# Adjacency marks held as fp32 in two PSUM banks instead of f16 in SBUF

## What was changed

The marks of one tile are written as fp32 to a PSUM tensor of two banks (1024 elements per partition); the running sum and the product read them there. The second operand of the running sum, earlier the marks again, is now a zero broadcast along the row. The product still writes f16 ranks to the SBUF tile, and takes over the wait for the transposes of the chunk before; the compare waits for the product of the tile before it instead. The experts' outputs go to the two halves of the same PSUM tensor.

```diff
--- before.py
+++ after.py
@@ -101,6 +101,7 @@
         running = shared[:, 1, :].rearrange("p (t n) -> p t n", t=CT)
         rank_t = (shared[:, 2, :], sb("rank_t", [P, NB * CH], f16)[:, :])
         wanted = sb("wanted", [P, SG], f16)
+        nought = sb("nought", [P, 1], f32)
         found = sb("found", [P, CT, SG], u32)
         valid = sb("valid", [P, CT, SG], f32)
         floor = sb("floor", [P, 2, CT], f32)
@@ -212,7 +213,8 @@
         pairs_in = near[:, :, :, :].rearrange("p a b c -> p (a b c)")[:, 0:GB * QT * 2 * C].rearrange("p (g t c) -> p g t c", g=GB, t=QT)
 
         bank = [ctx.enter_context(nc.psum_tensor(f"slot{i}", [P, CH], f32)) for i in range(NRING)]
-        rk_ps = [ctx.enter_context(nc.psum_tensor(f"rk_ps{i}", [P, CH], f32)) for i in range(2)]
+        marks = ctx.enter_context(nc.psum_tensor("marks", [P, N], f32))
+        rk_ps = [marks[:, i * CH:(i + 1) * CH] for i in range(2)]
         fin_ps = ctx.enter_context(nc.psum_tensor("fin_ps", [P, CH], f32))
         y_ps = rk_ps
 
@@ -227,6 +229,7 @@
         s_member = sem("member_done")
         s_running = sem("running_count_done")
         s_ranked = sem("ranks_done")
+        s_nought = sem("nought_ready")
         s_top = sem("top_chain")
         s_rows = sem("rows_chain")
         s_row = sem("neighbour_rows_ready")
@@ -770,20 +773,21 @@
         def _(dve):
             def make_member(k, i):
                 dve.wait_ge(s_adj[i], 16 * (k + 1))
-                wait(dve, s_turned[i], 16 * k)
-                dve.tensor_scalar(member[:, i, :], adj_in[:, i, :], 0.0, None, ALU.not_equal).then_inc(s_member, 1)
+                wait(dve, s_ranked, CT * k + i)
+                dve.tensor_scalar(marks[:, :], adj_in[:, i, :], 0.0, None, ALU.not_equal).then_inc(s_member, 1)
 
             def count_members(k, i):
 
                 dve.wait_ge(s_member, CT * k + i + 1)
                 if i == 0:
                     wait(dve, s_floor, k)
-                dve.tensor_tensor_scan(running[:, i, :], member[:, i, :], member[:, i, :], 0.0, ALU.add, ALU.max)\
+                dve.tensor_tensor_scan(running[:, i, :], marks[:, :], nought[:, 0:1].broadcast_to([P, N]), 0.0, ALU.add, ALU.max)\
                     .then_inc(s_running, 1)
 
             def rank_members(k, i):
                 dve.wait_ge(s_running, CT * k + i + 1)
-                dve.tensor_tensor(member[:, i, :], member[:, i, :], running[:, i, :], ALU.mult).then_inc(s_ranked, 1)
+                wait(dve, s_turned[i], 16 * k)
+                dve.tensor_tensor(member[:, i, :], marks[:, :], running[:, i, :], ALU.mult).then_inc(s_ranked, 1)
 
             def find_members(k, i):
                 dve.wait_ge(s_ranked, CT * k + i + 1)
@@ -1166,6 +1170,8 @@
             dve.sem_inc(s_lgd, 1)
             dve.sem_inc(s_routed, 1)
             dve.memset(feat_end[:, :], float(FEAT + N)).then_inc(s_fe, 1)
+            dve.memset(nought[:, :], 0.0).then_inc(s_nought, 1)
+            dve.wait_ge(s_nought, 1)
             for i in range(CT):
                 make_member(0, i)
                 count_members(0, i)
```

## The program it belongs to

```python
mask = A != 0
pri = -jnp.arange(N, dtype=jnp.float32)
scores = jnp.where(mask, pri, neg_inf)
vals, idx = jax.lax.top_k(scores, S)            # S = 25, N = 1024
valid = vals > neg_inf
feats = jax.vmap(lambda x, i: x[i])(X, idx)
feats = jnp.where(valid[..., None], feats, neg_inf)
agg = feats.max(axis=2)
degree = mask.sum(axis=-1)
agg = jnp.where((degree <= S)[..., None], jnp.maximum(agg, 0.0), agg)
out = jax.nn.relu(jnp.einsum('bnf,fo->bno', jnp.concatenate([X, agg], axis=-1), W) + b)
```

## The kernel as it stood

| what | before |
|---|---|
| time, median of 3 runs (lowest to highest) | 1308.52 us (1308.45 to 1309.14) |
| profiled execution: its own time / its span | 1307.39 us / 1305.6 us |
| TensorE matmul (PE) busy | 1231.9 us, 94% |
| VectorE (DVE) busy | 1092.1 us, 84% |
| ScalarE (ACT) busy | 956.2 us, 73% |
| GpSimd (POOL) busy | 983.6 us, 75% |
| mean TensorE clock granted | 0.99 of full speed |

### Its profile

The page is one execution under the profiler, slowest core; times in us unless marked ns, Lnnn a source line. Parts: engine busy times, 40 slices in busy tenths (PEclk is TensorE's granted clock), DMA queues, the critical chain, the costliest instruction groups (busy, mean ns, idle before and its releaser), DMA issues.

```text
span 1305.6 us, 24402 instructions
## 1 busy us (share of the span) xinstructions
PE 1231.9 (94%) x6928; PEld 707.7 (54%) x6928; DVE 1092.1 (84%) x2095; ACT 956.2 (73%) x1028; POOL 983.6 (75%) x806
## 2 busy tenths in 40 slices
PE   1999999999999999999999999999999985999994
PEld 0444444445444544445444544444445475999994
DVE  7979898989898989898989898988988764556876
ACT  2696988797869786977788788978897652555553
POOL 1788787888888888888888888888878654777665
PEclk9999999999999999999999999999999997999998
DMA  8535333433333424342433343334244495335754
GB/s 230 137 76 132 90 95 88 119 105 95 93 105 105 120 70 116 104 113 76 129 97 97 91 121 88 99 89 123 56 112 127 121 167 113 94 97 176 206 159 146
DMA packets 181187, 149.35 MB, mean 114 GB/s; under 512 B 85218, under 2 KB 159332, under 8 KB 181092
## 3 DMA queue, kind: packets, MB, share of 16 engines
q1 hardware_dynamic: 146752, 92.16, 28.2%
q0 software_dynamic: 25088, 51.50, 14.2%
q10 hardware_dynamic: 9252, 4.67, 1.3%
HBM read 97.80 MB, written 33.67 MB: 101 GB/s over the span
## 4 chain that ended last, share of the span: by engine, by line
PE 57%; POOL 16%; issue 9%; DVE 9%; DMA 4%; SPq 3%; ACT 1%; POOLq 0%; DVEq 0%; ACTq 0%
PE slot L1282 40%; PE slot L1381 9%; POOL dispatched L559 8%; POOL near L548 8%; PE rk_ps L1390 4%; DVE onehot L872 2%; DMA xin<-in_x 1%; SPq L462 1%; DMA near<-feat,nb_row 1%; PE slot L1365 1%; SPq L461 1%; DVE agg L882 1%; DMA feat<-xs 1%; DMA onehot<-dispatched 1%; SPq L453 1%
## 5 line engine op out<-in xcount | busy, mean ns | idle before, releaser
L1282 PE MATMUL slot<-onehot,xparts 128*128 128x512 f16 x4352 | 957.8, 380 | 33.6 <-DVE onehot L872 28.0
L548 POOL DMA_INDIRECT near<-feat,nb_row x512 | 658.7, 1287 | 190.4 <-issue 152.4
L1282 PEld LDWEIGHTS slot<-onehot,xparts 128*128 128x128 f16 x4352 | 424.9, 98 | 533.3 <-issue 43.4
L621 ACT ACTIVATE onehot<-onehot,one 128x2048 f16<-128x2048 f16 x190 | 368.8, 1989 | 0.0
L613 ACT ACTIVATE onehot<-rank_t,slot_bias 128x2048 f16<-128x2048 f16 x96 | 186.7, 1992 | 86.9 <-PE slot L1282 86.9
L613 ACT ACTIVATE onehot<-shared,slot_bias 128x2048 f16<-128x2048 f16 x94 | 182.7, 1991 | 52.0 <-PE slot L1282 43.4
L559 POOL DMA_INDIRECT dispatched<-pay,pos_i x128 | 165.9, 1296 | 59.5 <-issue 38.1
L882 DVE TENSOR_TENSOR agg<-slot,agg 128x512 f32<-128x512 f32 x256 | 174.3, 681 | 31.5 <-PE slot L1282 26.8
L597 POOL DMA_INDIRECT pair_rows<-onehot x144 | 154.0, 1070 | 59.7 <-issue 48.9
L1381 PE MATMUL slot<-onehot,xs 128*128 128x128 f32 x1152 | 156.3, 279 | 6.0 <-DVE xs L1096 4.9
L781 DVE TENSOR_TENSOR_SCAN shared<-shared 128x1024 f16<-128x1024 f16 x64 | 146.7, 2292 | 2.2
(11 more groups left out here) (150 smaller groups left out, 792.3 us busy)
## 6 DMA issues: line engine op xcount, KB each, us to landing
adj_in<-in_adj SPq DMA_DIRECT2D x64, 512.0 KB, 4.6
onehot<-dispatched SPq DMA_DIRECT2D x144, 64.5 KB, 1.9
near<-feat,nb_row POOLq DMA_INDIRECT x512
near<-pair_rows SPq DMA_DIRECT2D x14, 512.0 KB, 4.3
dispatched<-fill SPq DMA_DIRECT2D x16, 322.5 KB
xin<-in_x SPq DMA_DIRECT2D x8, 512.0 KB
feat<-xs SPq DMA_DIRECT2D x8, 512.0 KB, 4.6
shared<-in_L_ffn_w SPq DMA_DIRECT2D x2, 2048.0 KB
```

The lines of the kernel that those rows point to most:

```text
L548: pool.indirect_dma_start(out=near[:, i, c, :], out_offset=None, in_=feat[:, :], in_offset=bass.IndirectOffsetOnAxis(ap=nb_row[:, h, i, c: ...
L621: last = act.activation(part, part, ACT.Relu, bias=one[:, 0:1], scale=-1.0)
L1282: last = pe.matmul(bank[r][:, :], xparts[:, h, j, part_, :], onehot[:, r, j * CH:(j + 1) * CH], start=(j == 0 and part_ == 0), stop=(j == ...
```

## Measured

Change in run time: +2.6%.

The kernel became slower: 1343.0 us median of 4 runs (1341.47 to 1343.84) against 1308.68 us of the kernel before, a ratio of 1.0265 with a 95% interval of 1.0252 to 1.0278. The profiled execution has a span of 1339.7 us, 34.1 us more than before.

The account below looks back on a forecast made before the run. TensorE was taken to bound the chunk phase (busy 297.5 of 300 us), VectorE having about 10% to spare. 1308.5 us plus 3 in the head plus 5 in the chunks gave about 1316 us, range 1305 to 1330.

Parts of the forecast that it names:

- Compare and product go to about 1.2 us: VectorE's rank work: fp32 marks in PSUM add 0.53 us to each, 1.06 us per tile, 4.2 us per chunk.
- The running sum (scan) is bound by its own recurrence: VectorE's largest of the three rank operations, 2292 ns for 1024 elements, unchanged by where the marks lie.
- About 3 us of it show in the head: Before the first matmul, four tiles run one after another on VectorE; about 3 of the added 4.2 us show.
- VectorE lags where it makes the low parts of the next batch's features: Chunk phase: VectorE, at some 96%, lags a few microseconds at that slot; about 0.3 us per chunk, 5 us, reach TensorE.
- The faster way: Chunk phase: quicker gathers end row waits, TensorE regains most of 8 us idle against 3 us in head; 1304 us, faster 0.17.

## Review

### Why the prediction was wrong

I had forecast 1316 us, in 1305 to 1330 us; 1343.0 us was measured. The direction was right, the size wasn't.

The main cause of the outcome: compare and product at 1.2 instead of 0.7 us add 4.2 us of VectorE time to each chunk, ahead of hand-offs on which TensorE's small products of the chunk before (neighbour product, transposes, logits) wait; TensorE's waits from 60 to 1020 us grew from 7.7 to 28.7 us. With the change left whole and only VectorE's lookups left out (5.2 us per chunk, somewhat more than the change added), the kernel took 1302.4 us, below the 1306.4 us of the kernel before; with the marks left in SBUF as f16 and idle reductions added to VectorE, it took 1359.9 us. Hence it is VectorE's time, and not PSUM by itself, that makes the loss.

- *Compare and product go to about 1.2 us.* Right: 1219 and 1214 ns. The two have different reasons. With fp32 marks in SBUF the product still took 1214 ns but the compare 688 ns: the type slows the one, the place the other. The Trainium skill, VectorE: DVE Perf Modes, section Why PSUM operands drop a tier, has an fp32 operation with any operand in PSUM fall to the single rate; by that, the compare slows down though only its output lies there, and the trace agrees.
- *The running sum (scan) is bound by its own recurrence.* Its duration held in every place tried: 2292 ns with f16 or fp32 marks in SBUF, 2290 ns with fp32 marks in PSUM. That it is the recurrence is my reading of it.
- *About 3 us of it show in the head.* Right: the first matmul came at 31.2 instead of 28.0 us.
- *VectorE lags where it makes the low parts of the next batch's features, and about 0.3 us per chunk, 5 us in all, reach TensorE.* This step failed, in the place of the wait and in its size. TensorE's waits for the low parts, 3.9 us before, were gone: in the chunk laid side by side in both kernels VectorE had made them right behind a wait of 4.43 us for gathered rows, and these waits for rows vanished. The lag reached TensorE at other hand-offs: the logits (waits of 13.7 us), the neighbour product (7.4 us) and the transposes (7.0 us). About 31 us came behind the head (34.1 - 3.2), 2 us per chunk on average, most of it in the odd chunks: most of these grew from 64.5 to 68.3 us, most even ones from 63.1 to 64.4 us. I had taken VectorE's idle time, less its waits for rows, as room for the added 4.2 us wherever in the chunk it lies, and the 0.3 us were worked out from no row. The idle time lies elsewhere: VectorE waits 2.4 us for TensorE as an odd chunk begins, and its longest other wait, those 4.43 us for gathered rows, stood behind the logits. Between the two it runs nearly without a gap, in both kernels, and the ranks' work is all at slots 0 to 11. So ScalarE's scaling of the next batch began 3.3 us later in the chunk, and the logits, at which TensorE had waited 0.38 us before, waited 2.22 us. The row to read was that 0.38 us: this chain already ended in a wait, so it had no slack, whatever the engine's share was.
- *TensorE's busy time stays.* Assumed without saying; it rose by 10.6 us. After five of the six waits of 2.2 us at the logits TensorE's clock fell for a while to the lower of its two levels (after one of them the 4 us from 412 us show a granted clock of 0.61), so that part of a wait's cost can lie behind it; after the sixth it stayed at full speed.
- *The faster way: the running sum no longer reads two streams from SBUF, gathers run quicker beside it, the waits for them vanish, 1304 us.* Its mechanism happened: gathers went from 1287 to 1130 ns, those that began inside a running sum from 2255 to 943 ns, and VectorE's waits for gathered rows from 21.8 us in 600 to nothing. What counts is the place of the marks, and not the second stream: with a broadcast zero as second operand and the marks still in SBUF, gathers that began inside a running sum took 2255 ns again. The step that failed is that TensorE gets the time: the waits that vanished stood behind the hand-offs at which TensorE waits, and VectorE had lost more ahead of them.

Placing TensorE's small products one slot later didn't help the change (1349.3 against 1343.0 us, from another chip) and made the kernel before slower (1314.9 against 1306.4 us).

### What to carry to other kernels

An engine's idle share is slack only if it lies between the added work and the next hand-off on the path; look for the chain from the last point at which that engine waits for the bottleneck to the point at which the bottleneck waits for it, and a wait of a few tenths of a microsecond at its end says that it is full. Moving an intermediate result to PSUM or to fp32 can be paid by each operation that touches it (here by compare and product, not by the running sum), so read from the rows what each operation takes with that type and that place before counting what the move frees. Giving GpSimd quicker gathers is worth little when the same move takes more time from VectorE ahead of the hand-offs that count.

### What the runs showed of the hardware that was not expected

Marks in PSUM shortened GpSimd's indirect gathers from 1287 to 1130 ns on average, and the scatters of rows from 1296 to 1167 ns, with the same transfers. With fp32 marks in SBUF gathers took 1283 ns, so it is the place that counts. The rows of single gathers say which VectorE operation made the difference: the running sum. Gathers that began while one ran, from 60 to 1020 us, took 2255 ns on average with f16 marks in SBUF (45 of them), 2255 ns with a broadcast zero in place of the second stream (45), 2134 ns with fp32 marks in SBUF (46), and 943 ns with fp32 marks in PSUM (57); in the kernel before, one that began at 476.99 us ended at 479.55 us, behind the end of the running sum at 478.79 us. The Trainium skill, SBUF — State Buffer, section SBUF: two separate sides, has VectorE and GpSimd share one pair of ports, which a VectorE operation in a two-port mode, or with two SBUF inputs against a GpSimd operation that reads SBUF, holds until it ends. The trace agrees: with the marks in SBUF the running sum has two SBUF inputs, the broadcast zero included, and with the marks in PSUM one. At 1.3 us each, the 45 of 486 gathers make about 120 of the 157 ns, an estimate from these counts. The product had a smaller part: gathers that began inside it took 1095 ns before (24) and 944 ns after (38). Gathers that overlapped a one-hot and no running sum stayed long, 1413 ns before and 1551 ns after.

The time lost per microsecond added to VectorE's busy time was 0.76 us with fp32 marks in SBUF (23.7 of 31.2), 0.77 us with added reductions (53.5 of 69.8) and 0.57 us with the change (34.3 of 60.4), the only one of the three with quicker gathers. That the gathers make this difference is likely but wasn't isolated.
